# Slot 0's queries of the first attention moved from the attention block into the opening block

## What was changed

The opening now folds the first head pair's query, key, value and output weights during its slot 0, in one spare PSUM bank; projects the queries of slot 0 for both heads into that bank, one after the other, and rotates and splits them; and projects those of slot 1. The spare bank is won by turning the values of all slots in one bank where there were two. The attention block starts with the scores of slot 0 and the rotation of slot 1, and its program order interleaves these. Tiles and semaphores that both blocks use are made outside of them.

```diff
-        TURNED = lambda s: c.ps[:, 6 + s % 2, 0:TG * KVR]
+        TURNED = c.ps[:, 6, 0:TG * KVR]
+        SPARE = c.ps[:, 7, :]
+        FIRST = lambda h: c.ps[:, 3 - h, :]
...
             def turn_keys(s):
 
                 pe.wait_ge(rope_read, s + 1)
-                after(pe, values_done, s - 1)
+                after(pe, values_done, s)
                 for i in range(TG):
                     t = s * TG + i
-                    ins = nc.tensor.transpose(TURNED(s)[:, i * KVR:(i + 1) * KVR], a.keys[0:KVR, t * P:(t + 1) * P], c.ident[0:KVR, 0:KVR])
+                    ins = nc.tensor.transpose(TURNED[:, i * KVR:(i + 1) * KVR], a.keys[0:KVR, t * P:(t + 1) * P], c.ident[0:KVR, 0:KVR])
                 ins.then_inc(turned, 1)
...
+            def fold():
+
+                pe.wait_ge(stage_in, 16)
+                fold_product(nc, SPARE[:, 0:P], stage, 0).then_inc(fold_ready, 1)
+
+                pe.wait_ge(fold_ready, 1)
+                fold_product(nc, SPARE[:, P:2 * P], stage, 1)
+                fold_output_product(nc, SPARE[:, 2 * P:], stage).then_inc(a.wo_ready, 1)
+
+            def first_queries(h):
+
+                pe.wait_ge(fold_lo, 1)
+                pe.wait_ge(a.wo_lo, 1)
+                pe.wait_ge(q2_lo, 1)
+                after(pe, a.rope_read, h)
+                after(pe, a.swap_done, h)
+                project_a(nc, a, 0, 0, h, SPARE).then_inc(a.proj_ready, 1)
+
+            def second_queries(h):
+
+                pe.wait_ge(q2_lo, NG)
+                project_a(nc, a, 0, 1, h, FIRST(h)).then_inc(a.proj_ready, 1)
...
             project(0, slice(2, 3))
+            fold()
             for s in range(1, NG):
                 if s + 1 < NG:
                     turn_rows(s + 1)
                 project(s, slice(0, 3))
                 turn_keys(s - 1)
-
-            pe.wait_ge(stage_in, 16)
-            pe.wait_ge(q2_lo, NG)
-            for h, bank in ((0, Q1), (1, Q2)):
-                fold_product(nc, bank, stage, h).then_inc(fold_ready, 1)
+                if s < NG - 1:
+                    first_queries(s - 1)
+            for h in range(2):
+                second_queries(h)
             turn_keys(NG - 1)
...
         @block.scalar
...
+            def fold():
+                act.wait_ge(a.wo_ready, 1)
+                for h in range(2):
+                    ins = fold_upper(nc, SPARE[:, h * P:(h + 1) * P], stage, a.wh[:, 0], h)
+                ins.then_inc(fold_hi, 1)
+                nc.scalar.copy(a.woh[:, 0, :], SPARE[:, 2 * P:]).then_inc(a.wo_hi, 1)
+
+            def first_swap(h):
+                act.wait_ge(a.rope_read, h + 1)
+                swap_a(nc, SPARE, a.swapped[:, h, :]).then_inc(a.swap_done, 1)
+
+            def first_hi(h):
+                act.wait_ge(a.rotated, h + 1)
+                nc.scalar.copy(a.qh[:, 0, h, :], a.raw[:, h, :]).then_inc(a.q_hi, 1)
 
...
                 nc.scalar.copy(a.q2[:, slot(s)], Q2).then_inc(q2_hi, 1)
+                if s == 0:
+                    fold()
...
+                if s == 2:
+                    first_swap(0)
                 if s + 1 < NG:
                     norm_hi(nc, c, norm, act, s + 1, norm_banks)
                 queries(s)
                 if s >= 1:
                     keys_values(s - 1)
-            for h, bank in ((0, Q1), (1, Q2)):
-                act.wait_ge(fold_ready, h + 1)
-                fold_upper(nc, bank, stage, a.wh[:, 0], h).then_inc(fold_hi, 1)
+                if s == 2:
+                    first_swap(1)
+            first_hi(0)
+            first_hi(1)
             keys_values(NG - 1)
...
         @block.vector
...
+            def fold():
+                dve.wait_ge(fold_hi, 1)
+                dve.wait_ge(a.wo_hi, 1)
+                for h in range(2):
+                    ins = fold_lower(nc, SPARE[:, h * P:(h + 1) * P], stage, a.wh[:, 0], a.wl[:, 0], h)
+                ins.then_inc(fold_lo, 1)
+                nc.vector.tensor_tensor(a.wol[:, 0, :], SPARE[:, 2 * P:], a.woh[:, 0, :].bitcast(F32), ALU.subtract).then_inc(a.wo_lo, 1)
+
+            def first_rope(h):
+                dve.wait_ge(a.proj_ready, h + 1)
+                times_table(nc.vector, c, a.raw[:, h, :], SPARE, ALL_ROWS, C_COSA).then_inc(a.rope_read, 1)
+
+            def first_sines(h):
+                dve.wait_ge(a.swap_done, h + 1)
+                rows = a.swapped[64:128, h, :]
+                times_table(nc.vector, c, rows, rows, ROT_ROWS, C_SINA).then_inc(a.sin_done, 1)
+
+            def first_lo(h):
+                dve.wait_ge(a.q_hi, h + 1)
+                nc.vector.tensor_tensor(a.ql[:, 0, h, :], a.raw[:, h, :], a.qh[:, 0, h, :].bitcast(F32), ALU.subtract).then_inc(a.q_lo, 1)
...
+                if s == 2:
+                    first_rope(0)
                 if s + 1 < NG:
                     norm_lo(nc, c, norm, dve, s + 1, norm_banks)
                 if s + 2 < NG:
                     norm_rows(nc, c, norm, dve, s + 2)
                 queries(s)
+                if s == 0:
+                    fold()
+                if s == 2:
+                    first_sines(0)
+                    first_rope(1)
+                if s == 3:
+                    first_sines(1)
             dve.wait_ge(others_in, 32)
             nc.vector.reciprocal(c.inv_temperature[:], c.temperature[:])
-            for h, bank in ((0, Q1), (1, Q2)):
-                dve.wait_ge(fold_hi, h + 1)
-                fold_lower(nc, bank, stage, a.wh[:, 0], a.wl[:, 0], h)
+            first_lo(0)
+            first_lo(1)
...
+            def first_rotate(h):
+                pool.wait_ge(a.sin_done, h + 1)
+                pool.wait_ge(a.rope_read, h + 1)
+                nc.gpsimd.tensor_tensor(a.raw[64:128, h, :], a.raw[64:128, h, :], a.swapped[64:128, h, :], ALU.add).then_inc(a.rotated, 1)
+                pool.wait_ge(a.rotated, h + 1)
...
 
                 pool.wait_ge(rotated, s + 1)
+                if s == NG - 1:
+                    for h in range(2):
+                        first_rotate(h)
                 if s >= 1:
...
+def project_a(nc, a, half, s, h, out):
+
+    g = slice(s * G, (s + 1) * G)
+    nc.tensor.matmul(out, a.wl[:, half, 0, h, :], a.q1h[:, g], start=True, stop=False)
+    nc.tensor.matmul(out, a.wh[:, half, 0, h, :], a.q1l[:, g], start=False, stop=False)
+    nc.tensor.matmul(out, a.wl[:, half, 1, h, :], a.q2[:, g], start=False, stop=False)
+    nc.tensor.matmul(out, a.wh[:, half, 1, h, :], a.q2[:, g], start=False, stop=False)
+    return nc.tensor.matmul(out, a.wh[:, half, 0, h, :], a.q1h[:, g], start=False, stop=True)
...
+def fold_output_product(nc, bank, stage):
+    for h in range(2):
+        ins = nc.tensor.matmul(bank[64 * h:64 * h + 64, 0:D], stage[:, A_V + h * KVR:A_V + (h + 1) * KVR], stage[:, A_O + h * D:A_O + (h + 1) * D], start=True, stop=True)
+    return ins
...
-        first_bank = lambda n, h: c.ps[:, (3 + h, 5 - 3 * h)[n], :] if n < 2 else PROJ(h)
+        first_bank = lambda n, h: c.ps[:, 3 - h, :] if n == 1 else PROJ(h)
...
-            pe.wait_ge(stage_in, 16)
-            fold_output(0, OUT(0))
-            for n in range(2):
-                for h in range(2):
-                    project(n, h)
             for j in range(2):
                 scores(0, 0, j)
             for h in range(2):
...
-            fold_output(0, OUT(0))
-            swap(0, 0)
-            swap(0, 1)
             swap(1, 0)
-            queries_hi(0, 0)
+            exps(0, 0, 0)
             swap(1, 1)
-            queries_hi(0, 1)
+            exps(0, 0, 1)
             queries_hi(1, 0)
-            exps(0, 0, 0)
+            swap(2, 0)
+            exps(0, 0, 2)
             queries_hi(1, 1)
-            exps(0, 0, 1)
-            swap(2, 0)
             swap(2, 1)
-            exps(0, 0, 2)
+            exps(0, 0, 3)
             queries_hi(2, 0)
-            exps(0, 0, 3)
             queries_hi(2, 1)
             fold_query(1)
             exps(0, 1, 0)
...
-            fold_output(0, OUT(0))
-            rope(0, 0)
-            rope(0, 1)
             rope(1, 0)
-            sines(0, 0)
+            row_max(0, 0, 0)
             rope(1, 1)
-            sines(0, 1)
+            row_max(0, 0, 1)
             sines(1, 0)
-            queries_lo(0, 0)
+            rope(2, 0)
+            row_max(0, 0, 2)
             sines(1, 1)
-            queries_lo(0, 1)
-            row_max(0, 0, 0)
-            row_max(0, 0, 1)
-            rope(2, 0)
             rope(2, 1)
-            row_max(0, 0, 2)
+            row_max(0, 0, 3)
             sines(2, 0)
-            row_max(0, 0, 3)
+            turn_squares(0, 0, 0)
             sines(2, 1)
-            turn_squares(0, 0, 0)
             turn_squares(0, 0, 1)
             fold_query(1)
             row_max(0, 1, 0)
...
-            for n in range(2):
-                for h in range(2):
-                    rotate(n, h)
+            for h in range(2):
+                rotate(1, h)
```

(27 more changed lines are left out.)

## The program it belongs to

```python
def attn_a(x, q_a_w, q_b_w, kv_a_w, kv_b_w, o_w):   # 16 heads, 64 pass + 64 rotated, V_D = 128
    q = (x @ q_a_w.T @ q_b_w.T).reshape(B, S, H, QK_D).transpose(0, 2, 1, 3)
    q_pass, q_rot = q[..., :NOPE_D], q[..., NOPE_D:]
    ckv = x @ kv_a_w.T
    k_pass_c, k_rot = ckv[..., :KV_RANK], ckv[..., KV_RANK:]
    kvb = (k_pass_c @ kv_b_w.T).reshape(B, S, H, NOPE_D + V_D).transpose(0, 2, 1, 3)
    k_pass, v = kvb[..., :NOPE_D], kvb[..., NOPE_D:]
    q_rot, k_rot = apply_rope(q_rot), apply_rope(k_rot)     # k_rot is shared by all heads
    scores = concat(q_pass, q_rot) @ concat(k_pass, k_rot).T
    out = softmax(scores) @ v
    return out.transpose(0, 2, 1, 3).reshape(B, S, H * V_D) @ o_w.T

x = x + attn_a(layernorm(x), ...)     # 4 layers, one after the other
x = x + experts(layernorm(x), ...)
x = x + attn_b(layernorm(x), ...)
x = x + experts(layernorm(x), ...)
```

## The kernel as it stood

| what | before |
| --- | --- |
| median of 3 runs | 1565.04 us (1563.7 to 1566.32) |
| the profiled execution: its own time, its span | 1564.71 us, 1562.9 us |
| mean granted TensorE clock | 0.975 of full speed |
| busy share: TensorE, VectorE, ScalarE, GpSimd | 93%, 75%, 54%, 41% |
| TensorE busy from 0 to 20 us, 20 to 40 us | 7.63, 15.60 us |
| TensorE busy from 40 to 50, 50 to 60, 60 to 70 us | 5.09, 7.22, 4.70 us |
| granted clock in those five stretches | 1.00, 0.91, 0.83, 0.66, 0.68 |
| TensorE busy from 90 to 100 us, granted clock | 9.48 us, 1.00 |

### One profiled run, no edit

The page is one execution under the profiler, slowest core; times in us unless marked ns, Lnnn a source line. Parts: engine busy times, 40 slices in busy tenths (PEclk is TensorE's granted clock), DMA queues, the critical chain, the costliest instruction groups (busy, mean ns, idle before and its releaser), DMA issues. The chain is left out here.

```text
span 1562.9 us, 26377 instructions
## 1 busy us (share of the span) xinstructions
PE 1456.6 (93%) x8888; PEld 1264.5 (81%) x8888; DVE 1172.5 (75%) x2629; ACT 848.5 (54%) x2068; POOL 636.2 (41%) x517
## 2 busy tenths in 40 slices
PE   5689999999699999996999999999999979999998
PEld 4467777777588888885899999999999868888887
DVE  6689888889775555567888888888888777555554
ACT  3678888888332333333767666666766523333332
POOL 2568888887200000004666666666666410000000
PEclk9799999999799999997999999999999989999999
DMA  2054444445400010001322222232131200000001
GB/s 99 17 125 113 114 120 105 111 115 118 132 21 21 21 41 0 1 1 41 88 68 62 69 55 74 61 69 68 42 89 41 62 21 21 21 24 38 0 1 55
DMA packets 47542, 91.52 MB, mean 59 GB/s; under 512 B 5184, under 2 KB 25664, under 8 KB 47424
## 3 DMA queue, kind: packets, MB, share of 16 engines
q1 hardware_dynamic: 47424, 90.01, 22.9%
HBM read 29.18 MB, written 2.10 MB: 20 GB/s over the span
## 5 line engine op out<-in xcount | busy, mean ns | idle before, releaser
L1761 DVE TENSOR_TENSOR f_hidden<-ps,f_silu 128x512 f32<-128x512 f32 x128 | 87.7, 690 | 201.5 <-PE ps L116 201.4
L387 POOL TENSOR_TENSOR ab_swapped<-ab_swapped,const 128x512 f32<-128x512 f32 x124 | 160.3, 1293 | 168.1 <-ACT ab_swapped L382 168.1
L1652 ACT ACTIVATE f_silu<-ps 128x512 f32<-128x512 f32 x128 | 76.4, 598 | 277.1 <-PE ps L116 277.1
L114 PE MATMUL ps<-xh,f_wl 128*128 128x512 f32 x512 | 203.2, 397 | 1.6 <-DVE f_hidden L1761 1.6
L115 PE MATMUL ps<-xl,f_wh 128*128 128x512 f32 x512 | 202.8, 396 | 0.0
L116 PE MATMUL ps<-xh,f_wh 128*128 128x512 f32 x512 | 202.5, 396 | 0.0
L1463 POOL TENSOR_TENSOR ab_qk<-ab_qk,ab_swapped 128x512 f32<-128x512 f32 x124 | 170.2, 1373 | 9.7
L73 POOL TENSOR_TENSOR rstd<-shifted,minus_half 128x4 f32<-128x4 f32 x16 | 16.2, 1014 | 349.5 <-DVE shifted L67 349.4
L1226 ACT ACTIVATE ab_probs<-ab_probs,ab_negmax 128x128 f32<-128x128 f32 (+1 forms) x256 | 114.7, 449 | 80.5 <-DVE ab_negmax L1327 78.6
L114 PE MATMUL ps<-f_wh,f_hl 128*128 128x256 f32 x512 | 144.2, 282 | 0.4 <-DVE x L1777 0.4
L115 PE MATMUL ps<-f_wl,f_hh 128*128 128x256 f32 x512 | 143.9, 281 | 0.0
(11 more groups left out here) (204 smaller groups left out, 4435.2 us busy)
## 6 DMA issues: line engine op xcount, KB each, us to landing
ab_probsT<-ab_squares SPq DMA_DIRECT2D x128, 192.0 KB, 3.7
aa_probsT<-f_stages SPq DMA_DIRECT2D x64, 256.0 KB, 4.5
b_stages<-keys SPq DMA_DIRECT2D x64, 256.0 KB, 4.7
f_stages<-wf_in SPq DMA_DIRECT2D x16, 768.0 KB, 4.4
b_stages<-wb_qkv_in SPq DMA_DIRECT2D x8, 768.0 KB, 6.4
a_stage<-wa_in SPq DMA_DIRECT2D x8, 608.0 KB, 6.0
x<-x_in SPq DMA_DIRECT2D x4, 512.0 KB, 7.2
b_stages<-wb_out_in SPq DMA_DIRECT2D x8, 256.0 KB, 4.3
```

The lines of the kernel that those rows point to most:

```text
L114: nc.tensor.matmul(out, ll, rh, start=start, stop=False)
L387: return engine.tensor_tensor(by_batch(out), by_batch(src), table(c, rows, col), ALU.mult)
L1761: nc.vector.tensor_tensor(hidden[:, m, :], UP(m), silu[:, m, :], ALU.mult).then_inc(hid_done, 1)
```

## On the chip

Run time stayed within half a per cent, down by 0.19%.

The changed kernel takes 1561.12 us (median of 16 runs, 1559.39 to 1563.47), the kernel before 1564.62 us in the same comparison (16 runs, 1561.12 to 1566.32): a ratio of 0.9981, 95% interval 0.9975 to 0.9988. That is 3.5 us by the medians and 3.0 us by the ratio, where 7.5 were forecast. In the two profiled executions, which took 1564.71 and 1562.61 us, the gain is 2.1 us (spans of 1562.9 and 1560.8 us). A later comparison on another chip gave 0.9986 (0.9977 to 0.9995).

What follows compares the result with a forecast made beforehand. Near the change, a chain hopping between engines, not TensorE, was taken to bound the kernel. The opening grows 4.3 us and the block's start loses 11.8, net -7.5 us: 1557.5 us, range 1553.5 to 1562.

Steps and rivals of the forecast that it cites:

- forecast gain of 7.5 us: Whole kernel: the opening's 4.3 us growth less the 11.8 us saved at the attention block gives -7.5 us; faster 0.85.
- The first scores' gain would reach the end undiminished: Attention block's start to kernel end: TensorE is busy behind the start, so the start offset carries through whole.
- the 11.8 us: Head of the attention block: output fold, four projections and slot 0's rotation, from 52.78 to 64.57 us, come off whole.
- the four first score products would keep their pace: Attention block: rotations of slots 1 and 2 beside them need about as much ScalarE and GpSimd time as before.
- The opening would grow by 4.3 us: Opening: its last product's end moves from 52.47 to 56.7 us, through the last slot's delay and two added rotations.
- 1.6 us for the delay of the last slot: Opening: a 0.58 us swap before ScalarE's cast of normalised rows and a projection on TensorE, 1.6 us for both.
- the 2.64 forecast: Opening's end on GpSimd: two more rotations at 1.32 us follow its last one, 2.64 us.
- put at 2.75 us: Opening's end after the last rotation: ScalarE's second cast 0.6, then cast 1.1 and subtraction 1.05 us of the last keys.
- The fold would fall into waits and cost little: Opening: the early fold falls mostly into waits for normalised rows; no size given.
- One bank for turned values costs little: Opening: each turn comes after the copy it now waits for, so sharing one bank costs little; no size given.
- The strongest counter-case: Opening pays each insertion at every hop and slot 1's later rotation delays first exponentials: 1566 to 1570 us; slower 0.05.

## Looking back

### Why the prediction was wrong

The direction was right and the time lay inside the range of 1553.5 to 1562 us, but the forecast gain of 7.5 us was more than twice what was measured (3.5 us by the medians, 3.0 by the ratio, 2.1 us between the profiled executions). What failed:

1. **The first scores' gain would reach the end undiminished.** This is the main cause, and the step that failed. The prediction took the 11.8 us from the attention block's first matmul to its first scores off whole, less what the opening grows, and said that the four first score products would keep their pace because the rotations beside them need as much engine time as before. They do, but they start later relative to the scores. Before the change slot 1's first rotation on GpSimd began at 64.04 us, 0.5 us ahead of the first scores at 64.57; after it, it began at 63.52 us, 4.4 us behind the first scores at 59.09. The scores moved by 5.5 us and this rotation by 0.5. Slot 1's second rotation even came later than before, from 66.33 to 67.67 us, because the change put slot 0's maxima between the steps of slot 1's rotations. Slot 1's first maximum stands, in program order, behind the chain that these rotations open (splits, slot 2's rotations, casts, the second pair's fold): it moved by 2.2 us only, from 79.14 to 76.89, though its own scores were done by about 72.2 us. From there the 2.2 us went on to the end, 2.1 us in the span.

   Two runs that changed only the order of the same work show it. With the steps of slot 1's rotations moved forward past slot 0's first maxima, part of the way back to the order before the change, ScalarE's first spread copy, with which the pipeline runs, came 2.8 us earlier beyond the 0.55 us by which the opening wandered (at most some 0.3 us of this is TensorE's clock); the kernel took 1559.02 us against 1563.06 for the kernel before, which its time alone does not tell from the changed kernel's. With slot 1's first maxima put ahead of the second pair's fold, the maximum came 3.9 us earlier beyond the wander and the kernel took 1555.77 us against 1563.06. The latter order also helps the kernel before, but less: by 2.0 us at the maximum and 1.7 us in time (1561.38 against 1563.12). So it accounts for 1.9 us of the 3.3 us that were lost between the first scores and slot 1's first maximum.

   TensorE's clock has a part ahead of that maximum, as slot 0's third maximum waits for TensorE: where the clock rose 2.2 us sooner, with the second swap of slot 0's queries put behind ScalarE's last query casts, slot 1's second rotation came 1.1 us and the spread copy 1.2 us earlier beyond the first scores. Behind the maximum it sets nothing: from there to the spread copy took 12.54 us before the change at a granted clock of 0.80, 12.55 us after it at 0.69, and 12.53 us at 0.97 with the maxima ahead of the fold.

2. **The opening would grow by 4.3 us.** It grew by 6.3. The sum had 1.6 us for the delay of the last slot; it was 2.9 us, since two swaps of slot 0's queries stand ahead of ScalarE's query casts of that slot and the prediction counted one: the cast of the normalised rows slipped by 1.6 us behind the first, and the query cast slipped by another 1.3. With the second swap put behind those casts, the query cast followed the cast of the normalised rows 1.3 us sooner, as in the kernel before (6.61 and 6.60 us, 7.91 in the changed kernel), and the opening's end came 0.9 us sooner. The two added rotations took 2.60 us, near the 2.64 forecast. The stretch from the last rotation to the end was put at 2.75 us and measured 3.44 us: VectorE's two subtractions of query parts took 3.13 us between them, where two at 0.69 us would be 1.4, while GpSimd was rotating and then subtracting at the same time. (In the kernel before, the same subtraction took 1.64 us beside a GpSimd rotation and 0.69 us with GpSimd idle.) No run took GpSimd's work away from beside them. The page "SBUF — State Buffer" of the Trainium skill, section "Who interferes with whom", says that a VectorE instruction with two SBUF inputs contends with a GpSimd instruction that reads SBUF; the trace agrees: VectorE's subtractions with one input in PSUM took 0.68 to 0.69 us in the same kernel, beside a GpSimd subtraction of 1.54 us too.

3. **The fold would fall into waits and cost little.** That much held: with the fold and the one bank for turned values alone in the opening, it ended at 52.50 us, as before (52.47), or 0.3 us later if counted from the first rows of x. But it also gave nothing, since TensorE's earlier start on the projections went into a longer stretch at half its clock (0.23 us gained of 1.03); that kernel took 1562.02 us against 1563.06, which is not told from no gain. The prediction gave the fold no term of its own; the 11.8 us that leave the block contain it.

4. **One bank for turned values costs little, as each turn comes after the copy it now waits for.** The reason was wrong for the last turn: in the kernel before it started at 45.91 us, ahead of the copy at 48.22 us that it now waits for. The changed kernel's TensorE waited 0.97 us there. The conclusion stands by the traces: with the fold and the one bank alone TensorE waited 3.22 us at that turn, and the opening still ended at 52.50 us; in the changed kernel the last turn ends at 52.07 us and the opening's end, at 58.78, hangs on the rotations and not on it.

The strongest counter-case named in the prediction was that the opening's engines pay in full for each inserted operation and that a later rotation of slot 1 holds the block back. The second half had the right mechanism, though it placed it at the first exponentials instead of at slot 1's first maximum. It took 3.3 us of the block's gain. It was priced only as a way to lose everything, and no part of it was put into the likeliest case.

Open: even in the order that frees slot 1's maxima, 5.6 us at the first scores became 4.3 us at slot 1's first maximum and 3.8 us at the first spread copy. The traces point to slot 1's rotations again: in that order TensorE waited 2.65 us for slot 1's split queries before slot 1's first scores in the changed kernel, and 0.45 us, for exponentials, in the kernel before. No run tried both new orders together.

### What to carry to other kernels

A gain at the first product of a stage is worth what the last input of the stage's steady state gains: follow each input of the pipeline's first full step, and see how far its own first instruction moved (here the first rotation of slot 1 moved by 0.5 us of 5.5, and the second came 1.3 us later). Engines work in program order, so an instruction that is ready may stand behind a chain that is not (here slot 1's first maximum, ready at 72.2 us, ran at 76.89); when work is moved ahead of a stage, the order inside it needs to be read anew. Where work goes in ahead of an engine's next step, count every piece on that engine, once for each.

### What the runs showed of the hardware

TensorE's clock after an idle stretch came back at different moments in kernels with the same products in the block. After 7.0 us of waiting, the changed kernel's block began at 59.09 us at half speed (1.2 GHz, 0.43 us from one product of 512 columns to the next) and came to full speed (2.4 GHz, 0.23 us) at about 64.0, 4.9 us later. In three more traces with the same opening it took 4.4 to 4.8 us. With the second swap of slot 0's queries put behind ScalarE's last query casts it took 2.7 us after 6.2 us of waiting, from 58.75 to about 61.5. There slot 0's third maximum came 1.4 us earlier (64.71 instead of 66.12), of which 0.3 us is the earlier start of the block, and the second rotation of slot 1 likewise (66.26 instead of 67.67). A comparison of two traces at the head of a stage has to allow for 1 us of this. The page "TensorE: Matmul & The Clock Gate" of the Trainium skill, section "What's actually happening", says that the point of the change of speed varies by half a microsecond either way with where the first product lands. The traces agree in kind, and the four with the same opening lie within 0.5 us, but the two kernels differ by 2.2 us (4.9 against 2.7), more than the page allows, and the measurement decides.

Taking 1.1 us of TensorE work, the output fold, away from the head of the block gained only 0.2 us at the first scores: the projections began 1.03 us earlier, at half speed as before, and full speed came some 0.6 us later (57.2 against 56.6 us). Both blocks opened at 52.8 us.
